# Fp16 bias products, the final wait on SyncE, and the 64-row third tile's second product with weights kept still

**Trace summary.** How to read it: one execution, slowest core, us unless ns; L and a number is a source line. 1 busy time by engine, 2 the same in 40 slices (tenths; PEclk the granted TensorE clock), 3 DMA queues, 4 the chain that set the end, 5 groups by cost and what they waited for, 6 DMA issues and landing times.

```text
span 178.0 us, 4435 instructions
## 1 busy us (share of the span) xinstructions
PE 163.5 (92%) x1572; PEld 136.2 (77%) x1572; DVE 119.0 (67%) x301; ACT 103.5 (58%) x249; POOL 86.4 (49%) x95
## 2 busy tenths in 40 slices
PE   6999999889999999899999899999999999998900
PEld 5766678887546989788889788988888989887700
DVE  0476688679580999965999972997981994590000
ACT  2346687599901387927488845759754791842100
POOL 5002153584470502454838766849765707436430
PEclk9999999999955999999999999999999999999975
DMA  5369950045159574556988988558979102222350
GB/s 144 110 220 294 370 185 4 0 122 154 29 132 303 192 256 141 175 175 125 303 264 207 303 235 178 182 151 247 260 201 213 23 11 32 31 34 31 37 66 4
DMA packets 24800, 27.33 MB, mean 154 GB/s; under 512 B 4954, under 2 KB 20002, under 8 KB 24770
## 3 DMA queue, kind: packets, MB, share of 16 engines
q1 hardware_dynamic: 19490, 21.08, 36.7%
q0 software_dynamic: 3856, 5.33, 17.2%
q10 hardware_dynamic: 1424, 0.54, 1.1%
HBM read 21.26 MB, written 5.69 MB: 151 GB/s over the span
## 4 chain that ended last, share of the span: by engine, by line
PE 59%; DVE 19%; issue 6%; ACT 5%; POOL 3%; DMA 2%; ACTq 0%; DVEq 0%; POOLq 0%
PE bank L1460 23%; PE bank L1452 9%; PE bank L1220 8%; DVE wlo L1041 7%; PE bank L1422 4%; POOL out_rows L814 3%; DVE xn L1123 2%; PE bank L1273 2%; DVE xs L1123 2%; PE bank L1261 2%; PE bank L1320 2%; DMA out_rows<-sim,ids 2%; ACT shared L586 2%; ACT whi L520 2%; PE bank L1250 2%
## 5 line engine op out<-in xcount | busy, mean ns | idle before, releaser
L586 ACT ACTIVATE shared<-bank,b_sb 128x256 f32<-128x256 f32 (+1 forms) x96 | 33.0, 429 | 13.6 <-DVE xs L1123 5.1
L1041 DVE SCALAR_TENSOR_TENSOR wlo<-stage,whi 128x1024 f16<-128x1024 f32 x32 | 37.6, 1219 | 3.0 <-ACT whi L520 3.0
L814 POOL DMA_INDIRECT out_rows<-sim,ids x14 | 25.3, 1809 | 23.3 <-ACT sim L612 17.4
L520 ACT ACTIVATE whi<-stage 128x1024 f16<-128x1024 f32 x32 | 31.9, 1051 | 0.0
L795 POOL DMA_INDIRECT xg<-xn_rows,ids x16 | 19.4, 1215 | 14.0 <-DVE xlo L1103 6.2
L1220 PEld LDWEIGHTS bank<-ones 128*128 128x128 bf16 x272 | 19.3, 111 | 8.9 <-issue 6.8
L1220 PE MATMUL bank<-ones 128*128 128x128 bf16 x272 | 23.7, 241 | 1.7 <-POOL ident L699 1.7
L1460 PE MATMUL bank<-whi,xs 128*128 128x256 f16 x128 | 21.6, 272 | 0.5 <-ACT sim L612 0.5
L1460 PE MATMUL bank<-whi,xn 128*128 128x256 f16 x128 | 21.6, 273 | 0.0
L803 POOL DMA_INDIRECT ctx_sb<-xn_rows,ids x8 | 11.5, 1440 | 15.9 <-DVE neggamma L1115 15.0
L1452 PE MATMUL bank<-sim,whi 128*128 128x256 f16 x64 | 17.5, 273 | 0.0
(11 more groups left out here) (177 smaller groups left out, 358.3 us busy)
## 6 DMA issues: line engine op xcount, KB each, us to landing
stage<-in_L_ffn_w SPq DMA_DIRECT2D x64, 256.0 KB, 4.3
xs<-in_x SPq DMA_DIRECT2D x4, 256.0 KB, 6.5
xn_rows<-xn SPq DMA_DIRECT2D x4, 256.0 KB, 2.2
out_rows<-xs SPq DMA_DIRECT2D x4, 256.0 KB, 5.1
xn_rows<-xg SPq DMA_DIRECT2D x1, 528.0 KB, 7.8
out_rows<-xg SPq DMA_DIRECT2D x1, 512.0 KB, 8.2
out_rows<-sim,ids POOLq DMA_INDIRECT x17, 4.6
ctx_sb<-in_ctx ACTq DMA_DIRECT2D x2, 128.0 KB, 4.9
```

Of the source, the lines that this page charges most:

```text
L520: nc.scalar.activation(whi[:, e, which, r], w_stage(i)[:, r], ACT.Copy, scale=W_SCALE).then_inc(hi_ok, 1)
L586: return nc.scalar.activation(dst, src, ACT.Gelu_apprx_tanh, bias=b1_sb[:, e * FC + f:e * FC + f + 1], scale=1.0 / (X_SCALE * W_SCALE))
L814: pool.indirect_dma_start(out=out, out_offset=rows_of(e * JT + t), in_=ysb[e][:, t, :], in_offset=None, compute_op=ALU.add).then_inc(added ...
L1041: v.scalar_tensor_tensor(out=wlo[:, e, which, r], in0=w_stage(i)[:, r], scalar=W_SCALE, in1=whi[:, e, which, r], op0=ALU.mult, op1=ALU.sub ...
```

**Timings so far.**

| what | value |
|---|---|
| time, median of 3 runs (lowest, highest) | 180.56 us (179.31, 180.96) |
| the profiled execution: its own time, its span | 179.81 us, 178.0 us |
| busy share of the span: PE, DVE, ACT, POOL | 92%, 67%, 58%, 49% |
| PE line 1460 on `x2T` (third tile, second product), 64-row weights, 256 columns | 32 matmuls of `whi`, 32 of `wlo`, 32 more on `kv` |
| granted clock, 45:48, 48:50, 50:58 us, 58:60 us | 1.00, 0.61, 0.50, 0.83 |
| granted clock, every stretch from 85 to 170 us | 1.00 |
| second gather of the first pair: start of its issue; median of gathers from issue to landing | 47.98 us; 2.8 us |
| PE idle before matmuls from 58 to 170 us, by the waits | 1.7 us in 4 waits |

**Task.**

```python
x = x + jnp.tanh(g_xattn[0]) * _L0_xattn_ref(_layernorm(x), ctx_512, ...)
# mixture of 8 experts, two of them for each of the 1024 rows
x2 = _layernorm(x).reshape(-1, 256)
gate_probs = jax.nn.softmax(x2 @ gate_w + gate_b, axis=-1)
weights, selected = jax.lax.top_k(gate_probs, 2)
weights = weights / jnp.sum(weights, axis=-1, keepdims=True)
comb = jnp.zeros((1024, 8)).at[jnp.arange(1024)[:, None], selected].set(weights)
h = jax.nn.gelu(jnp.einsum('nd,edf->enf', x2, w1) + b1[:, None, :])      # 256 -> 1024
expert_out = jnp.einsum('enf,efd->end', h, w2) + b2[:, None, :]          # 1024 -> 256
out = jnp.einsum('ne,end->nd', comb, expert_out)
x = x + jnp.tanh(g_ffn[0]) * out.reshape(x.shape)
```

**Patch.** The weights of the rows and b2 are scaled and split into fp16 halves on GpSimd (three more operations in each of the two groups, and three and a copy of the identity ahead), laid out so that one fp16 matmul with 24 contracted rows gives all three partial products; the eight fp32 bias matmuls become eight fp16 ones, the dummy matmuls between them are taken out and 50 stand behind them in place of 6. VectorE's four bias additions scale by a constant and stand together. The wait for the last scatters moves from GpSimd to SyncE. The third tile's second product takes the 128 x 128 weight blocks as the stationary operand and the 64 hidden rows as the moving one, 48 matmuls for 24; ScalarE copies the transposed result from bank 6, and two matmuls turn it back. The last six matmuls of the second tile stand inside the branches, between the product and the turning back.

```diff
@@ -28,6 +28,8 @@
 X_SCALE = 2.0 ** 10
 W_SCALE = 2.0 ** 10
 H_SCALE = 2.0 ** 6
+B2_SCALE = 2.0 ** 6
+COMB_SCALE = 2.0 ** 12
 LN_EPS = 1e-5
 SIM_EPS = 1e-6
 
@@ -91,6 +93,10 @@
         ebase = sb("ebase", [P, E], BF16)
         gb = sb("gb", [P, E], F32)
         b2_sb = sb("b2_sb", [E, D], F32)
+        b2_halves = sb("b2_halves", [3 * E, D], F16)
+        b2_low = sb("b2_low", [E, D], F16)
+        comb_halves = sb("comb_halves", [P, TT, 3, E], F16)
+        identh = sb("identh", [P, P], F16)
         b1_rows = sb("b1_rows", [E * FC, P], F32)
         b1_sb = sb("b1_sb", [P, E * FC], F32)
         gates = sb("gates", [P, 2], F32)
...
@@ -177,9 +184,10 @@
         atcol = kv[:, :, :].rearrange("p a b -> p (a b)").bitcast(F16).rearrange("p (t c) -> p t c", t=TT * KTOP)
         mean_of = x2T[:, 0, 0, :]
         pT = [xn[:, HB * b:HB * b + HB, :].rearrange("p a b -> p (a b)") for b in range(B)]
-        combT = kvT_all[0:E, :]
+        combT = kvT_all[0:3 * E, 0:N // 2].bitcast(F16)
         ysb = [sim[:, 0, :, :]] * (E - 1) + [stage[:, 0, 0:2 * D].rearrange("p (t d) -> p t d", t=2)]
         ysb3 = [sim[:, 1, 0, :], negbeta[:, :]]
+        y3T = rmask[:, :, :, :].rearrange("p a b c -> p (a b c)").rearrange("p (c t) -> p c t", c=DC)
 
 
         x_in = [sem(f"x_in{b}") for b in range(B)]
...
@@ -408,6 +423,11 @@
                 sp.dma_start(xn_rows[t[0] * P:(t[-1] + 1) * P, D:RW].rearrange("(h p) e -> p h e", p=P),
                              comb[:, t[0]:t[-1] + 1, :]).then_inc(comb_out, 16)
 
+            sp.wait_ge(b2_high_ok, 1)
+            sp.dma_start(b2_halves[E:2 * E, :], b2_halves[0:E, :]).then_inc(b2_copied, 16)
+            sp.wait_ge(b2_low_ok, 1)
+            sp.dma_start(b2_halves[2 * E:3 * E, :], b2_low[:, :]).then_inc(b2_copied, 16)
+
             store_rows(0)
             store_rows(1)
             store_weights(0)
@@ -423,6 +443,7 @@
                              xs[:, HB * b:HB * b + HB, :]).then_inc(res_out, 16)
             for n in range(STG + 1, NW):
                 load_weights(n)
+            sp.wait_ge(added, 32 * E)
 
         @block.scalar
         def _(act):
@@ -562,7 +583,7 @@
             high_part(0, 1)
             for half in range(2):
                 act.wait_ge(comb_t, half + 1)
-                nc.scalar.copy(combT[:, half * 4 * P:(half + 1) * 4 * P], bank[half][0:E, :]).then_inc(combT_ok, 1)
+                nc.scalar.copy(combT[:, half * 4 * P:(half + 1) * 4 * P], bank[half][0:3 * E, :]).then_inc(combT_ok, 1)
             nc.scalar.preload_act_table(ACT.Gelu_apprx_tanh)
             for i in range(1, EARLY):
                 for half in range(2):
@@ -601,16 +622,20 @@
                     for r in range(2):
                         gelu(e, 2 * q + r, hact[:, q % 2, r, :], bank[q][:, r * 2 * P:(r + 1) * 2 * P]).then_inc(act_ok, 1)
 
-            def rows_back(e):
-
-                for t in range(2):
-                    act.wait_ge(y_mm, 2 * e + t + 1)
-                    if e == E - 1:
-                        act.wait_ge(lo_ok, 2 * NW)
-                    elif e >= 1:
-                        act.wait_ge(added, 32 * e)
-                    nc.scalar.activation(ysb[e][:, t, :], bank[4 + t][:, 0:D], ACT.Copy,
-                                         scale=wcol[:, e % 3, t:t + 1]).then_inc(y_ok, 1)
+            def rows_back(e, t):
+
+                act.wait_ge(y_mm, 2 * e + t + 1)
+                if e == E - 1:
+                    act.wait_ge(lo_ok, 2 * NW)
+                elif e >= 1:
+                    act.wait_ge(added, 32 * e)
+                nc.scalar.activation(ysb[e][:, t, :], bank[4 + t][:, 0:D], ACT.Copy,
+                                     scale=wcol[:, e % 3, t:t + 1]).then_inc(y_ok, 1)
+
+            def third_columns(e):
+
+                act.wait_ge(y3T_mm, e + 1)
+                nc.scalar.copy(y3T[:, :, :].rearrange("p c t -> p (c t)"), bank[6][:, 0:DC * T3]).then_inc(y3T_ok, 1)
 
             def third_gelus(e):
 
@@ -627,7 +652,7 @@
                 act.wait_ge(y3_mm, e + 1)
                 if e >= 2:
                     act.wait_ge(added3, 16 * (e - 1))
-                nc.scalar.activation(ysb3[e % 2][0:T3, :], bank[4][0:T3, 0:D], ACT.Copy,
+                nc.scalar.activation(ysb3[e % 2][0:T3, :], bank[6][0:T3, D:2 * D], ACT.Copy,
                                      scale=wcol3[0:T3, e % 2:e % 2 + 1]).then_inc(y3_ok, 1)
 
             def second_half(e):
@@ -636,10 +661,14 @@
                     third_gelus(e)
                 with act.Else():
                     act.sem_inc(act3_ok, FC)
-                rows_back(e)
+                rows_back(e, 0)
                 with act.If(has_third(act, counts, e)):
+                    third_columns(e)
+                    rows_back(e, 1)
                     third_rows_back(e)
                 with act.Else():
+                    act.sem_inc(y3T_ok, 1)
+                    rows_back(e, 1)
                     act.sem_inc(y3_ok, 1)
 
             def another_tile(e):
@@ -720,8 +749,13 @@
             def scale_b2():
 
                 pool.wait_ge(gate_in, 48)
-                pg.tensor_scalar(b2_sb[:, :], b2_sb[:, :], H_SCALE * W_SCALE, 0.0, ALU.mult,
-                                 ALU.add).then_inc(b2_ok, 1)
+                pg.tensor_scalar(b2_sb[:, :], b2_sb[:, :], B2_SCALE, 0.0, ALU.mult, ALU.add).then_inc(b2_ok, 1)
+                pool.wait_ge(b2_ok, 1)
+                pg.tensor_copy(b2_halves[0:E, :], b2_sb[:, :]).then_inc(b2_high_ok, 1)
+                pool.wait_ge(b2_high_ok, 1)
+                pg.tensor_tensor(b2_low[:, :], b2_sb[:, :], b2_halves[0:E, :], ALU.subtract).then_inc(b2_low_ok, 1)
+                pool.wait_ge(ident_ok, 1)
+                pg.tensor_copy(identh[:, :], ident[:, :]).then_inc(identh_ok, 1)
 
             def deviation(k, b):
 
@@ -760,6 +794,11 @@
                                       wkg[:, t, :].rearrange("p h k -> p (h k)").unsqueeze(2).broadcast_to(
                                           [P, n * KTOP, E]), ALU.mult))
                 pg.tensor_tensor(comb[:, t, :], wmask[:, t, 0, :], wmask[:, t, 1, :], ALU.add).then_inc(comb_ok, 1)
+                pool.wait_ge(comb_ok, k + 1)
+                link(pg.tensor_scalar(lgc[:, t, :], comb[:, t, :], H_SCALE * W_SCALE * COMB_SCALE, 0.0, ALU.mult, ALU.add))
+                link(pg.tensor_copy(comb_halves[:, t, 0:3:2, :], lgc[:, t, :].unsqueeze(2).broadcast_to([P, n, 2, E])))
+                pg.tensor_tensor(comb_halves[:, t, 1, :], lgc[:, t, :], comb_halves[:, t, 0, :],
+                                 ALU.subtract).then_inc(halves_ok, 1)
 
             sim_deviation(0)
             scale_b2()
@@ -871,7 +910,6 @@
                                 pool.reg_add(tile, tile, 16)
                                 pool.wait_ge(more_added, pool.snap(tile, min_val=16, max_val=16 * E * JT))
                                 pool.sem_inc(more_done, 1)
-            pool.wait_ge(added, 32 * E)
 
         @block.vector
         def _(dve):
@@ -1169,19 +1207,18 @@
             def add_bias(b):
 
                 dve.wait_ge(bias_mm, b + 1)
-                v.tensor_tensor(xs[:, HB * b:HB * b + HB, :].rearrange("p a b -> p (a b)"),
-                                xs[:, HB * b:HB * b + HB, :].rearrange("p a b -> p (a b)"),
-                                bank[BIAS_BANK[b]][:, :], ALU.add).then_inc(bias_ok, 1)
-
-            add_bias(0)
-            add_bias(1)
+                v.scalar_tensor_tensor(out=xs[:, HB * b:HB * b + HB, :].rearrange("p a b -> p (a b)"),
+                                       in0=bank[BIAS_BANK[b]][:, :], scalar=1.0 / (B2_SCALE * COMB_SCALE),
+                                       in1=xs[:, HB * b:HB * b + HB, :].rearrange("p a b -> p (a b)"),
+                                       op0=ALU.mult, op1=ALU.add).then_inc(bias_ok, 1)
+
+            for b in range(B):
+                add_bias(b)
             dve.wait_ge(gathers_sent, 1)
             low_part(0, 0)
             low_part(0, 1)
-            add_bias(2)
             dve.wait_ge(rows_out, 16 * B)
             token_low(0)
-            add_bias(3)
             low_part(1, 0)
             low_part(1, 1)
             counts = tile_counts(dve)
@@ -1402,9 +1439,11 @@
             logits(3)
             def weights_transposed(k):
 
-                pe.wait_ge(comb_ok, k + 1)
+                pe.wait_ge(identh_ok, 1)
+                pe.wait_ge(halves_ok, k + 1)
                 for i in GROUPS[k]:
-                    m = pe.transpose(bank[k][0:E, i % 4 * P:i % 4 * P + P], comb[:, i, :], ident[:, :])
+                    m = pe.matmul(bank[k][0:3 * E, i % 4 * P:i % 4 * P + P],
+                                  comb_halves[:, i, :, :].rearrange("p k e -> p (k e)"), identh[:, :], start=True, stop=True)
                 m.then_inc(comb_t, 1)
 
             keep_warm(36)
@@ -1414,22 +1453,24 @@
             weights_transposed(1)
             keep_warm(12)
             place(1)
-            pe.wait_ge(b2_ok, 1)
```

(95 more changed lines are left out.)

**Estimate beforehand.** TensorE was taken to bound the kernel from its first expert product at 58.92 us to about 168, with the stretch before also on the path; 180.6 - 4.2 - 3.6 - 0.2 = 172.6 us, 8 times in 10 between 169.5 and 176.5.

**After the run.** New time over old: 0.9617, so faster.

The changed kernel took 173.62 us in the median of 4 runs (172.47 to 173.78), the kernel before 180.44 us (179.31 to 180.96): a ratio of 0.9617, with a 95% interval of 0.9554 to 0.9679. The time is 6.8 us shorter; the spans of the two profiled executions differ by 178.0 - 171.7 = 6.3 us.

The account below looks back on a forecast made before the run.

Parts of the forecast that it names:

- The bias products shrink from 10 us to about 0.9: Ahead of the expert loop: eight fp16 bias products take about 8 x 0.11 = 0.9 us on TensorE.
- the first expert product starts 5.2 us earlier, 4.2 after a charge for the clock: Ahead of the loop: first expert product near 53.7 instead of 58.92 us; 1 us taken off for half clock.
- GpSimd's six added operations may push the gathers back by 0.4 us: Ahead of the loop: GpSimd's added operations may delay the token gathers, issued at 47.98 us before, by 0.4 us.
- The 50 dummies fit before the gather: TensorE ahead of the loop: 50 dummy matmuls behind the bias products fit before the gather; VectorE then decides.
- The start at 58.92 us in the kernel before: Baseline of the start term: TensorE's first expert product at 58.92 us, from which the 5.2 us gain was counted.
- The clock might stay at half in the loop, 1 us: When the expert products start: the clock may still be at half, paying back part; 1 us taken off.
- Three 64-column matmuls in 0.08 to 0.09 us, so 48 in 1.4, 0.25 for turning back, 3.6 us for the four experts: Third tile's second product: 2.6 us becomes 1.4 plus 0.25; 1.0 less per expert, 3.6 counted after waits for ScalarE's copy.
- Moving the final wait, 0.2 us: End of the program: moving the final wait gives perhaps 0.2 us.
- The strongest way to no gain: Half clock for 10 us of products costs 5 us; VectorE or weight loads take back the loop's 3.6; ends near 180.

**Why the prediction was right in sum and wrong in three of its terms.**

The forecast was 172.6 us, and 173.62 was measured, within its range. The main causes of the 6.8 us are two. The final wait for the scatters, moved from GpSimd to SyncE, shortened the end of the program: from the last scatter instruction's end to the end of the span it is 4.5 us, and 6.6 with that wait alone put back. The third tile's second product, with the weights kept still, shortened the loop over the experts: 107.9 us, and 109.85 with the old product alone put back, as before the change (109.88). The fp16 bias products are the third part, and not a sure one: the first expert product came at 56.95 us where it had come at 58.92, but with the old bias path alone put back it came at 57.28.

Undoing one alone in the changed kernel cost, by the medians of the times: 3.0 us for the third tile's second product (176.62 us), 2.2 us for the place of the final wait (175.78 us), and 1.2 us for the bias path (174.78 us); together 6.4. How well the parts add up is not shown: the changed kernel was not run again beside them, by the spans of the profiled executions the three are 1.8, 1.9 and 0.2 us, and by the ratios to the kernel before, 0.9869, 0.9783 and 0.9749 against 0.9617, they are 4.5, 3.0 and 2.4. Of these ratios only the first has an interval clear of the changed kernel's; the final wait's part rests on the end of the program, on which all eight traces agree.

That the sum came out near was luck. By the marks of the two traces the start gave 2.0 us where 4.2 were forecast, the loop 2.0 where 3.6 were, and the end of the program 2.4 where 0.2 were.

*The bias products shrink from 10 us to about 0.9, and the first expert product starts 5.2 us earlier, 4.2 after a charge for the clock.* The first half was right: 1.04 us. The start gained only 1.97 us in the two traces (58.92 to 56.95). Two steps of the sum failed, and a third held only because the first had failed.
- "GpSimd's six added operations may push the gathers back by 0.4 us": it was 3.1 us. This is the largest miss. GpSimd sends a trial DMA, a small gather, ahead of the first real one and waits for it, and the prediction did not count how much later the trial could go out before the gathers had to wait for it. Its issue moved from 41.78 to 46.55 us, by 0.4 because the whole stretch ran later, by 2.4 for the added operations and slower neighbours, and by 2.0 for a longer pause (2.64 us and not 0.6) before it; it lands 3.0 us after its issue, and the first gather waits for it. The row numbers that the gather needs were ready at 46.37 us, only 0.5 us later than before (45.91). With the trial sent early the second gather came 1.7 us sooner.
- "The 50 dummies fit before the gather": they did, as the gather was late, and not otherwise. TensorE first stood 2.0 us at the point where it waits for the tile counts, ready at 47.2 us, and loads them, with no matmuls queued to cover that; the granted clock then was 0.52 to 0.62 from 48 to 52 us, and the dummies took 4.2 us and not the 2.8 of the full clock. With the trial sent early they even took 5.5 us and became what the transposes waited for. With the trial sent early and 20 dummies the first product came at 55.14 us and the kernel took 171.40 us.
- The start at 58.92 us in the kernel before was taken as that of the code. The same bias code in the changed kernel reached the first product at 57.28 us, because the clock was at 1.2 GHz for 6.8 us and not for 10.2. One pair of the fp32 products with its three dummies took 0.90 us at the full clock and 1.58 at half. The Trainium skill says (TensorE: Matmul & The Clock Gate, section What's actually happening) that one kernel can have different numbers of matmuls at the low clock from run to run. Whether that is the cause no run here shows, as the two traces are of two kernels.

*The clock might stay at half in the loop, 1 us.* It did not: the granted clock was 1.00 from 52 us to the end of the last product.

*Three 64-column matmuls in 0.08 to 0.09 us, so 48 in 1.4, 0.25 for turning back, 3.6 us for the four experts.* The spacing was right, 0.029 us. The Trainium skill's table gives about 60 cycles for 64 columns (TensorE: Matmul & The Clock Gate, section Back-to-back issue gap), 25 ns at 2.4 GHz; the trace has 29, and the trace decides. The term was mis-sized at its edges. In the expert looked at the 48 took 1.63 us and not 1.4: they now start so early that VectorE has the second half of the hidden rows ready only at 130.53 us, and the thirteenth matmul starts at 130.59, 0.25 us behind the twelfth. The turning back took 0.32 us, and a step of 0.15 us at the branch ahead of the 48 comes on top. The four experts' stretches from the second products to the next transposes fell from 8.07 us to 7.43, 7.37, 7.35 and 7.18: 2.95 us. Of these 2.0 were left in the loop; 0.6 went ahead of the second pair's transposes among the first expert's products, where TensorE also waited 0.4 us for these gathered tiles, and 0.3 into longer third-tile first products of two experts. The 0.6 are no cost of the new product: with the old bias path and the new product the loop was 107.1 us long. With only the old product put back, it was 109.85 us long, as before (109.88).

*Moving the final wait, 0.2 us.* This was the worst term by ratio, and by luck it saved the sum. From the end of the last scatter instruction to the end of the span it was 6.9 and 6.6 us in the two kernels where GpSimd waits, and 4.4 to 4.5 us in all six where SyncE does. The prediction read the chain of waits, which ends at that last scatter instruction, and did not look at the 6.9 us behind it.

*The strongest way to no gain, half the clock far into the loop with VectorE and the weight loads taking the rest back,* did not occur: TensorE's waits from 50 us on rose from 1.7 to 4.7 us, and 2.1 of the 4.7 lie before the first expert product.

What stays open is why GpSimd pauses 2.64 us before the trial DMA. The Trainium skill (SBUF — State Buffer, section SBUF: two separate sides) says that GpSimd cannot write the descriptors of its DMA while VectorE holds the port pair that they share, as it does in a 2-port performance mode. VectorE had eight fp16 instructions that may be of this kind in a row from 43.73 to 45.59 us. Against this as the whole cause stands the run with the final wait on GpSimd, where the trial started before those eight had ended, as its timelines of GpSimd and VectorE show:

```profile
46.42 1.25 POOL L816 DMA_INDIRECT ctx_sb<-in_x,gidx  x1 [3.01 <-DMA xn_rows<-comb]
```

```profile
44.65 1.87 DVE L1059 TENSOR_SCALAR shared<-iota_r,rcf,idv 128x128 f16<-128x128 f16 x8
```

In each of the four profiled executions with the late trial an 8 KB instruction fetch lay in the pause, with its end 1.6 to 1.8 us before the trial's start; before the change, and with the old bias path, that fetch came only at 49.3 to 49.4 us and the pause was 0.6. Neither was tested.

**What to carry to other kernels.**

Before an engine's added work is called off the path, follow it to the next thing that waits for it, a DMA's landing above all, and count the slack there. Dummy matmuls are a fixed block of time on an in-order engine: as many as the wait can hold at the low clock, and no more. And look at the span behind the last row of the chain of waits: which engine holds the last wait was worth 2 us of 180 here.

**What the runs showed of the hardware that was not expected.**

- The place of a wait for the last DMA changed the end of the program by 2.1 us: 6.6 us from the last scatter instruction's end to the end of the span with the wait on GpSimd, 4.5 with it on SyncE and nothing else changed. The DMA engines were all but still from 169 us on in both.
- TensorE stood 1.6 to 2.1 us where it waits for two counts and loads them, once its queue of matmuls had run dry, in each run with the short bias products; by the stretches, the granted clock fell to 1.2 GHz within that time in four of the six, 0.5 us behind it in one and 0.8 us ahead of it in one. Behind the slow fp32 products the same loads left no gap in TensorE's work.
- One and the same stretch of bias code, in two kernels that differ elsewhere, ran at 1.2 GHz for 10.2 us in one (from 48.4 to 58.7 us) and for 6.8 us in the other (from 50.2 to 57.0 us).
